# Gating and experts of a mixture-of-experts layer in one block, and another order for the local attention layers, in a two-stage transformer kernel

**Trace summary.** One profiled execution on the slowest core, in us unless ns is written; L12 is line 12 of the kernel. 1 busy time (PEld: TensorE's weight loads), 2 busy tenths in 40 slices (PEclk: granted clock), 3 DMA queues, 4 the chain that ended last, 5 costly groups with the idle time before them and its releaser, 6 DMA issues. The chain is left out here.

```text
span 4188.8 us, 87847 instructions
## 1 busy us (share of the span) xinstructions
PE 3849.4 (92%) x34540; PEld 3147.2 (75%) x34540; DVE 2599.9 (62%) x4911; ACT 2061.3 (49%) x3777; POOL 1897.0 (45%) x1668
## 2 busy tenths in 40 slices
PE   8886997499975999999999999999999999999996
PEld 4564554499964788788888888888888888888885
DVE  4465553644445766776667766776667766776663
ACT  2332554122233555565556555665555655665552
POOL 0011221000014665666666665666666665665651
PEclk9986876699956999999999999999999999999998
DMA  2000000100002100211002100211002100211001
GB/s 89 1 1 12 1 1 22 31 21 21 1 16 62 40 23 22 59 43 31 23 20 68 40 24 24 57 42 31 23 20 69 45 19 23 58 47 26 23 20 54
DMA packets 102005, 131.44 MB, mean 31 GB/s; under 512 B 27839, under 2 KB 73186, under 8 KB 101602
## 3 DMA queue, kind: packets, MB, share of 16 engines
q1 hardware_dynamic: 101602, 125.86, 10.8%
HBM read 63.62 MB, written 4.19 MB: 16 GB/s over the span
## 5 line engine op out<-in xcount | busy, mean ns | idle before, releaser
L2032 POOL TENSOR_TENSOR l_norm<-l_norm,l_minus_half 128x16 f32<-128x16 f32 x192 | 601.8, 3134 | 41.6 <-DVE l_norm L2081 30.5
L1813 PE MATMUL psum<-l_wq_hi,l_xT_hi 128*128 128x512 f32 x1152 | 510.5, 443 | 16.1 <-DVE l_xT_lo L2063 14.0
L2023 POOL TENSOR_TENSOR l_rot<-l_raw,l_turn 128x256 f32<-128x256 f32 x384 | 285.5, 743 | 521.5 <-ACT l_raw L1954 496.6
L2029 POOL TENSOR_TENSOR l_qr<-l_qr,l_rot 128x512 f32<-128x512 f32 x384 | 501.3, 1311 | 44.2 <-DVE l_qr L2072 23.1
L1815 PE MATMUL psum<-l_wq_hi,l_xT_lo 128*128 128x512 f32 x1152 | 457.9, 398 | 0.0
L1814 PE MATMUL psum<-l_wq_lo,l_xT_hi 128*128 128x512 f32 x1152 | 456.9, 397 | 0.0
L1977 ACT COPY l_probT<-psum 128x512 f32<-128x512 f32 x384 | 221.0, 589 | 438.0 <-PE psum L1856 437.9
L1953 ACT ACTIVATE l_sq<-psum 128x512 f32<-128x512 f32 x384 | 229.5, 598 | 301.2 <-PE psum L1815 289.4
L1886 PE MATMUL psum<-l_wo,l_oT 128*128 128x256 f32 x1536 | 347.1, 379 | 0.8 <-ACT l_oT L1982 0.8
L1905 PE MATMUL psum<-l_y_hi,l_w_hi 128*128 128x256 f32 x1056 | 316.7, 300 | 25.9 <-DVE l_h L2139 25.9
L1886 PEld LDWEIGHTS psum<-l_wo,l_oT 128*128 128x128 f32 x1536 | 291.3, 190 | 44.5 <-ACT l_oT L1982 1.0
(11 more groups left out here) (295 smaller groups left out, 9286.0 us busy)
## 6 DMA issues: line engine op xcount, KB each, us to landing
l_v_even<-l_v_odd SPq DMA_DIRECT2D x168, 264.0 KB, 3.7
l_stage<-L_ffn_Wqkv SPq DMA_DIRECT2D x72, 256.0 KB, 3.1
ex_w<-L_ffn_w SPq DMA_DIRECT2D x16, 512.0 KB, 4.7
l_wo<-L_ffn_Wo SPq DMA_DIRECT2D x6, 1024.0 KB, 5.4
l_xs<-x_all SPq DMA_DIRECT2D x96, 64.0 KB
l_xs<-x_all SPq DMA_DIRECT2D x96, 63.5 KB
xa_wkv<-L_xattn_Wkv SPq DMA_DIRECT2D x2, 2048.0 KB, 14.4
l_stage<-L_ffn_W SPq DMA_DIRECT2D x12, 341.0 KB, 4.3
```

What stands on the lines that cost most here:

```text
L1813: nc.tensor.matmul(dst, xT_tile(xT_hi, d, t), wq_hi[:, d, cut], start=(d == 0), stop=False)
L2023: nc.gpsimd.tensor_tensor(r3[:, :, 0:HALF], q3[:, :, HALF:DH], sn[:, :, 0:HALF].to_broadcast([P, 8, HALF]), ALU.mult)
L2029: nc.gpsimd.tensor_tensor(qr[:, n % 4], qr[:, n % 4], rot[:, n % 2], ALU.add).then_inc(add_done, 1)
L2032: nc.gpsimd.tensor_tensor(norm[:, n % 4], norm[:, n % 4], minus_half[:], ALU.pow).then_inc(pow_done, 1)
```

**Starting point.**

| | us |
|---|---|
| median of 3 runs | 4190.73 |
| lowest and highest | 4186.88, 4193.18 |
| the profiled execution | 4190.5 |
| its span | 4188.8 |

**Reference program.**

```python
probs = jax.nn.softmax(logits, axis=-1)
g, eidx = jax.lax.top_k(probs, TOP_K)                 # TOP_K = 2 of E = 8
masked = jnp.where(fe[None, :] == jnp.arange(E)[:, None], fg[None, :], -jnp.inf)
vals, idx = jax.lax.top_k(masked, CAP)                # each expert keeps its CAP largest
gates = jnp.where(valid, vals, 0.0)
...
h = jax.nn.relu(jnp.einsum('ecd,edf->ecf', xe, w1))
ye = jnp.einsum('ecf,efd->ecd', h, w2) * gates[..., None]
y = jnp.zeros_like(xf).at[tok.reshape(-1)].add(ye.reshape(-1, d))
```

**Change tried.** The function `gating` is gone and its computation moves into `experts`, in one block with the products. TensorE works through a list of units (4 part products of a job, then 4 y products of the job before). After the units in `GATE_UNITS` it runs one product of the search: the 15 steps stand 3 or 4 units apart, the last products after units 56 and 58. VectorE runs the search and, between its steps, the low parts of the units that are due. The gates are therefore not known while the y products of the first eight jobs (`LATE`) are made, so ScalarE copies those to a buffer in SBUF, and VectorE multiplies them by the gates and adds them to x later, when the first y of the same batch with a later expert comes. The y products have three PSUM banks instead of four, since the search has the eighth bank. The first products start as soon as the inputs and weights that they need are split, with the input splits of the later batches between the search's steps. Separately, all the numbers of `TIMES` are replaced, and with them the interleaving of the steps of the local layers on every engine. The TensorE part of that table is shown.

```diff
+LATE = 2 * B
+GATE_UNITS = [7 + 3 * i + i // 4 for i in range(BITS // 2)] + [56, 58]
...
+        y_late = sb("y_late", [P, LATE, T, D])
...
+        gate_bank = bank[7]
+        YB = 3
+        LATE_TILES = T * LATE
+
+        units = []
+        for m in range(len(jobs) + 1):
+            if m < len(jobs):
+                units += [("part", NF * m + f) for f in range(NF)]
+            if m >= 1:
+                units += [("y", T * (m - 1) + t) for t in range(T)]
+        part_units = [u for u, (kind, n) in enumerate(units) if kind == "part"]
...
+                load(sp, 0)
+                sp.dma_start(ones[:], w["ones"]).then_inc(ones_loaded, 16)
+                sp.dma_start(upper[:], w["upper"]).then_inc(ones_loaded, 16)
+                load(sp, 1)
+                sp.wait_ge(in_low, B)
+                memory_loads(sp, mem, w)
+                for e in range(2, E):
+                    sp.wait_ge(split_low, 2 * (e - 2) + 2)
+                    load(sp, e)
...
+                for u, (kind, n) in enumerate(units):
+                    if kind == "part":
+                        m, f = n // NF, n % NF
+                        e, b = jobs[m]
+                        pe.wait_ge(split_low, 2 * e + 1)
+                        pe.wait_ge(in_low, b + 1)
+                        if n >= 4:
+                            pe.wait_ge(low_done, n - 3)
+                        for d in range(DC):
+                            for i, j in products:
+                                mm = nc.tensor.matmul(bank[n % 4][:], w1_parts[:, e % 2, i, d, f * P:(f + 1) * P], in_parts[:, j, b, d, :],
+                                                      start=(d == 0 and i + j == 0), stop=(d == DC - 1 and i == 1))
+                        mm.then_inc(h_full, 1)
+                    else:
+                        m, t = n // T, n % T
+                        e, b = jobs[m]
+                        pe.wait_ge(split_low, 2 * e + 2)
+                        pe.wait_ge(low_done, NF * m + NF)
+                        if n >= LATE_TILES + YB:
+                            pe.wait_ge(y_added, n - YB - LATE_TILES + 1)
+                        elif n >= YB:
+                            pe.wait_ge(y_kept, n - YB + 1)
+                        for f in range(NF):
+                            for i, j in products:
+                                mm = nc.tensor.matmul(bank[4 + n % YB][:, 0:D], h_parts[:, m % 2, i, f, t * P:(t + 1) * P], w2_parts[:, e % 2, j, f, :],
+                                                      start=(f == 0 and i + j == 0), stop=(f == NF - 1 and i == 1))
+                        mm.then_inc(y_full, 1)
+                    if u in GATE_UNITS:
+                        i = GATE_UNITS.index(u)
+                        if i == 0:
+                            pe.wait_ge(ones_loaded, 32)
+                        pe.wait_ge(counted, i + 1)
+                        if i < BITS // 2:
+                            nc.tensor.matmul(gate_bank[:, 0:3 * E], ones[:], counts[:].rearrange("p k e -> p (k e)"), start=True, stop=True).then_inc(totals, 1)
+                        elif i == BITS // 2:
+                            nc.tensor.matmul(gate_bank[:, 0:E], ones[:], count[:], start=True, stop=True).then_inc(totals, 1)
+                        else:
+                            nc.tensor.matmul(gate_bank[:, 128:128 + NT * E], upper[:], flat, start=True, stop=True).then_inc(totals, 1)
+                            nc.tensor.matmul(gate_bank[:, 256:256 + NT * E], ones[:], flat, start=True, stop=True).then_inc(totals, 1)
...
+                inputs_high(0)
                 act.wait_ge(to_exp, 1)
                 nc.scalar.activation(prob, prob, ACT.Exp).then_inc(exp_done, 1)
+                inputs_high(1)
+                inputs_high(2)
+                inputs_high(3)
+                high(0)
+                high(1)
+                for kind, n in units:
+                    if kind == "part":
+                        m = n // NF
+                        act.wait_ge(h_full, n + 1)
+                        if m >= 2:
+                            act.wait_ge(y_full, T * (m - 1))
+                        nc.scalar.activation(h_parts[:, m % 2, 0, n % NF], bank[n % 4][:], ACT.Relu).then_inc(high_done, 1)
+                        if n % NF == NF - 1 and m % B == 1 and m // B < E - 1:
+                            high(2 * (m // B + 1))
+                            high(2 * (m // B + 1) + 1)
+                    elif n < LATE_TILES:
+                        act.wait_ge(y_full, n + 1)
+                        nc.scalar.copy(y_late[:, n // T, n % T], bank[4 + n % YB][:, 0:D]).then_inc(y_kept, 1)
...
+                def parts_of_units(last):
+                    while parts[0] < len(part_units) and part_units[parts[0]] <= last:
+                        part_low(parts[0])
+                        parts[0] += 1
...
                 link(nc.vector.tensor_reduce(col[:], prob, AX, ALU.max))
                 nc.vector.tensor_tensor(prob, prob, col[:, :, None].to_broadcast(wide), ALU.subtract).then_inc(to_exp, 1)
+                inputs_low(0)
                 dve.wait_ge(exp_done, 1)
...
                     if k == 0:
 
                         link(nc.vector.scalar_tensor_tensor(rest[:], chosen[:], -4.0, prob, ALU.mult, ALU.add))
+                        low(0)
+                        low(1)
+                        inputs_low(1)
+                parts_of_units(0)
                 link(nc.vector.tensor_tensor(chosen[:], chosen[:], first[:], ALU.add))
                 link(nc.vector.tensor_tensor(gates[:], prob, chosen[:], ALU.mult))
+                parts_of_units(1)
                 link(nc.vector.memset(least[:], 0))
                 for k in range(3):
                     link(nc.vector.memset(digit[:, k], float((k + 1) * 2 ** (BITS - 2))))
                 link(nc.vector.tensor_copy(trial[:], digit[:]))
...
+                parts_of_units(2)
...
+                for i in range(BITS // 2):
+                    link(nc.vector.tensor_tensor(hits[:], gates[:, None].to_broadcast([P, 3, NT, E]),
+                                                 trial[:].bitcast(F32)[:, :, None, :].to_broadcast([P, 3, NT, E]), ALU.is_ge))
                     nc.vector.tensor_reduce(counts[:], hits[:].rearrange("p k n e -> p k e n"), AX, ALU.add).then_inc(counted, 1)
...
+                    link(nc.vector.tensor_scalar(digit_next[:], digit[:], 0.25, None, ALU.mult))
...
+                    mark(nc.vector.tensor_copy(digit_i[:], digit_next[:]))
+                    parts_of_units(GATE_UNITS[i] - 2)
+                    if i in (1, 3):
+                        inputs_low(2 + i // 2)
+                    if i in (5, 7):
+                        low(2 + i // 6)
                     dve.wait_ge(totals, i + 1)
...
+                parts_of_units(GATE_UNITS[-1] - 2)
+                dve.wait_ge(totals, BITS // 2 + 3)
...
+                    if n == 8:
+                        parts_of_units(GATE_UNITS[-1])
...
+                for u, (kind, n) in enumerate(units):
+                    if kind == "part":
+                        m = n // NF
+                        parts_of_units(u)
+                        if n % NF == NF - 1 and m % B == 1 and 1 <= m // B < E - 1:
+                            low(2 * (m // B + 1))
+                            low(2 * (m // B + 1) + 1)
+                    elif n >= LATE_TILES:
+                        (e, b), t = jobs[n // T], n % T
+                        if e == LATE // B and t == 0:
+                            for k in range(LATE // B):
+                                for s in range(T):
+                                    if k:
+                                        dve.wait_ge(late_added, (LATE // B * b + k - 1) * T + s + 1)
+                                    xs = x_all[:, b, s * D:(s + 1) * D]
+                                    nc.vector.scalar_tensor_tensor(xs, y_late[:, k * B + b, s], gates[:, b * T + s, k:k + 1], xs,
+                                                                   ALU.mult, ALU.add).then_inc(late_added, 1)
+                        dve.wait_ge(y_full, n + 1)
+                        if e == LATE // B:
+                            dve.wait_ge(late_added, (LATE // B * b + LATE // B - 1) * T + t + 1)
+                        else:
+                            dve.wait_ge(y_added, n - LATE_TILES - B * T + 1)
+                        xs = x_all[:, b, t * D:(t + 1) * D]
+                        nc.vector.scalar_tensor_tensor(xs, bank[4 + n % YB][:, 0:D], gates[:, b * T + t, e:e + 1], xs,
+                                                       ALU.mult, ALU.add).then_inc(y_added, 1)
+                dve.wait_ge(y_added, T * (len(jobs) - LATE))
...
-        "chunk": [-119, 141, 362, 401, 555, 602, 676, 1222, 1449, 1464, 1601, 1797],
-        "qk": [626, 722, 996, 1168, 1742, 1779, 2022, 2023],
-        "scores": [1368, 1491, 2187, 2556],
-        "probT": [1586, 1620, 1809, 1855, 2561, 2565, 2684, 2790],
```

(280 more changed lines are left out.)

**Predicted.** VectorE's chain was taken to bound the stretch ahead of the expert products, and a nearly full TensorE the local layers. 4190.7 minus 42 (66 - 24) minus 14 gave 4135 us, range 4108 to 4160 us.

**Outcome.** Change in run time: -2.5%.

The changed kernel takes 4085.58 us (4083.25 to 4088.54), the kernel before took 4190.06 us beside it: 104.5 us less, a ratio of 0.9752 with a 95% interval of 0.9739 to 0.9764. The profiled execution has a span of 4086.8 us, 102.0 us less.

The account below looks back on a forecast made before the run.

Parts of the forecast that it names:

- The search hidden behind the products: Mixture stage: running VectorE's softmax, top-2 and search chain beside TensorE's expert products removes 66 us, net 42 us gained.
- The start of the products: Mixture stage: expert products start about 11 us after the first input split at 721.7, at 733 instead of 799.4 us.
- What is given back: Mixture stage: costs of interleaving gating with expert products, 24 us in all, taken off the 66 us removed.
- The search's products: TensorE, mixture stage: eighteen small sums now stand between full products, costing 7 us with their switches.
- VectorE's second top-2 pass: Mixture stage: VectorE delays the first expert jobs while still doing this pass, 4 us.
- search step came late: Mixture stage: steps of the gating search that come late cost 3 us.
- The end of the search: Mixture stage: the last part of the gating search holds up the expert-2 weight split, 4 us.
- The buffered additions: Mixture stage: eight additions ahead of the first y of each of four jobs, with only three banks, cost 6 us.
- The new order of the local layers: Local layers: new order wins part of some 40 us of TensorE idle time; 14 us gained.
- The strongest way to be slower: Local layers: bubbles at each of 48 pairs, 1.5 us or more, lose 72 us, making 4221 us; slower had chance 0.04.

**Why the prediction was too small.**

The time fell by 104.5 us where some 55 us were forecast. The main cause of the outcome is that both halves of the change take idle time off TensorE, in all 86 of the 102 us between the two spans: its idle time falls from 339.4 to 253.4 us. The halves are nearly equal. With the new table of the local layers alone the kernel took 4132.95 against 4185.61 us, and these layers became 54 us shorter; with the gating and experts joined and the old table it took 4140.25 us, 45 us less.

- **The search hidden behind the products: a net 42 us forecast, 46.1 us in the trace up to the first output of the next stage. Right.** The start of the products was put at 733 us and came at 730.0. Measured from the first input split that is 69.9 us off the path, where 66 was forecast.
- **What is given back: 24 us forecast, 23.3 us in the trace, with other terms.** From the first product to the first output of the next stage the kernel takes 408.0 us instead of 384.7. The search's products cost 5.5 us of TensorE time (7 forecast). VectorE's second top-2 pass did not delay the first jobs, and no search step came late (4 and 3 us forecast): no such wait is in the trace. The end of the search cost 4.7 us of waiting and 2.7 us of slow clock behind it (4 forecast); moving two VectorE steps forward took both away. The buffered additions cost 6.4 us of waiting (6 forecast), and the 12 and 24 products behind the longest of these waits ran 2.6 us longer than at full clock. These terms make 21.9 of the 23.3 us; the rest is not taken apart. That the sum held was in part luck: 5.3 us of slow clock that the forecast had not named stood against 7 us for two waits that never came.
- **The new order of the local layers: 14 us forecast, 53.7 us in the trace. This is the step that failed, by the size of its term.** It was sized from one stretch of 472 us, in which TensorE was idle for 7 us; times six that gave a ceiling of some 40 us of idle time, of which a third was taken, and nothing for busy time. Three things were off. First, too small a share of the idle time was taken, without a row that said so: the steady pairs and the layer ends, for which the stretch stood, had 40.7 us of idle time, and the new order won 27.5 of it, all 21.0 in the steady pairs and 6.5 of 19.8 at the layer ends. Second, the ceiling left out the first two and the last two pairs and the end: 32.8 us of idle time lay there, and 9.1 were won. Third, busy time isn't fixed: the same 26588 instructions took 17.1 us less, 8.9 of it in the steady pairs, where the granted clock was 1.00 before and after, and 8.2 in the other parts, where it was partly low (in the filling of the first pair 0.89 before and 0.93 after). Together that is 53.7 us.
- **In the steady pairs the larger part of the gain is one wait that repeats.** In all but one of the 48 pairs a feed-forward product waited, mostly for 0.53 us, for one PSUM bank, because VectorE stood in front of a late transfer before it freed the bank. Moving that product behind four transposes in TensorE's order, and nothing else, shortened the kernel by 17.8 us, to 4167.77 us. That is 0.46 of the 0.77 us that a pair gained. Of the other 0.31 us, 0.10 are idle time that this move left and 0.21 are busy time. For the busy time only the traces speak: a pair has some 49 instead of 50 runs of products of one kind, so their number hardly changed. What a change of kind costs depended on the neighbour: the first fp32r product of 128x512 took 0.39 us behind a feed-forward product, 0.48 behind a transpose and 0.58 behind an output projection, against 0.40 inside a run. Which of these brings the 0.21 us no run tested. Nor did one take apart the 9.4 us of the first pair, the 8.9 us at the ends of layers and the 5.6 us of the remainder; that they come with the table is shown, which entries bring them is not.
- **The strongest way to be slower**, new waits of 1.5 us or more in every pair of the local layers, did not come about: the steady pairs have no TensorE wait left.

**What to carry to other kernels.**

Where one engine bounds a loop that runs dozens of times, list its waits within one period, and price each as its length times the number of periods: a wait of half a microsecond was worth 18 us here, and one number in an order table removed it. For the ceiling of a reordering take the idle time of the whole stage, with its filling, its layer ends and its tail (73.5 us here, not 40), don't cut it down without a row that says why, and don't count busy time as fixed. When a serial chain is laid between products, look at what stands on its last step: work queued behind the chain's end that the products need soon belongs ahead of it.

**What the hardware showed unexpectedly.**

A short wait of TensorE cost more than its length here, and not always the same. After the wait of 4.65 us the granted clock of the changed kernel was at the lower of its two levels, 1.2 GHz of 2.4:

```profile
825.50:828.00 2.50, 2.42 (x6) 1.94 (x7) 1.16 (x2) 0.00 (x0) 0.00 (x0) 0.50 0.08 11
828.00:830.00 2.00, 2.00 (x6) 1.53 (x5) 0.69 (x1) 0.60 (x1) 0.00 (x0) 0.50 0.88 316
830.00:832.00 2.00, 2.00 (x8) 1.62 (x7) 0.26 (x1) 0.60 (x1) 0.00 (x0) 0.72 0.55 195
832.00:834.00 2.00, 2.00 (x12) 1.69 (x11) 1.12 (x2) 0.66 (x2) 0.00 (x0) 1.00 0.00 0
```

It was back at full by 832 us, and the 24 products took 8.32 us instead of 5.63. A wait of 3.36 us, behind the same instruction in two kernels, was followed each time by 12 products in 2.90 us, where 12 such products take 1.67 at full clock. The 24 products behind those took 7.04 us in the changed kernel and 5.75 us with the weights split earlier, so the same wait cost 2.6 us of slow clock in one and 1.4 us in the other. With the same mixture stage and the old table of the local layers the figures of the changed kernel came again: 8.36 us and 7.07 us.

The clock can also differ where nothing was changed. In the stages ahead of the mixture, whose code is the same in all six kernels, the granted clock from 200 to 300 us was 0.86 in four traces and 0.93 in the two others, and the first input split starts at 721.7 to 722.6 us in the four and at 715.8 us in the two. So 6 us between two executions need not come from the change between them.

The Trainium skill says of this, in "TensorE: Matmul & The Clock Gate", Part 1, that the throttled state is the default and that "activity releases the throttle". The rows above agree: 0.50 behind the wait, 1.00 by 832 us. It also says that the moment at which the clock rises varies from run to run. Behind the wait of 4.65 us the two kernels with the same mixture stage show little of that, 8.32 and 8.36 us; from 200 to 300 us the clock did differ between traces of the same code, 0.86 and 0.93, and what made it differ stays open.
